# Gate logits from high and low parts: x split in two as the stationary side, the gate weight's two parts side by side as the moving side

## What was changed

The gate weight is split once into a high and a low part that stand side by side (`wg`, 128 x 16). The logits of a tile are now two fp32r matmuls, `x_hi` and `x_lo` as stationary sides, with the 16 columns of `wg` as moving side, accumulated in PSUM; VectorE then adds the two halves of 8 into `logit_sum` and takes the maximum from there. ScalarE's copy `xT` of each block goes; the logits wait for `x_lo`, and `x_lo` waits for `x_hi` alone.

```diff
+        wg = sb("wg", [P, 2, EXPERTS], F32R)
+        logit_sum = sb("logit_sum", [P, TILES, EXPERTS])
...
-        top_sum, top_rsum = (odd[:, n * TILES:(n + 1) * TILES] for n in (EXPERTS, EXPERTS + 1))
+        top_sum, top_rsum = (odd[:, n * TILES:(n + 1) * TILES] for n in (2 * EXPERTS, 2 * EXPERTS + 1))
...
             def x_high(a, par):
                 act.wait_ge(xT_psum, a + 1)
-                if first(a):
-                    act.activation(xT[:], even[:], ACT.Copy).then_inc(xT_ok, 1)
-                    round_off(x_hi[:, par, :], even[:], x_hi_ok)
-                else:
-                    round_off(x_hi[:, par, :], even[:], x_hi_ok)
-                    act.activation(xT[:], even[:], ACT.Copy).then_inc(xT_ok, 1)
+                round_off(x_hi[:, par, :], even[:], x_hi_ok)
...
+            act.wait_ge(wa_in, 32)
+            round_off(wg[:, 0], wa[:, 3 * D:], wg_hi_ok)
             tab_turned(0)
...
             def top_two(a):
+                dve.reduce_sum(logit_sum[:], odd[:, 0:2 * TILES * EXPERTS].rearrange("p (t h e) -> p t e h", h=2, e=EXPERTS),
+                               AX_X).then_inc(logit_sum_ok, 1)
+                dve.wait_ge(logit_sum_ok, a + 1)
                 for t in range(TILES):
-                    dve.max(top[:, t, :], odd[:, t * EXPERTS:(t + 1) * EXPERTS]).then_inc(top_ok, 1)
+                    dve.max(top[:, t, :], logit_sum[:, t, :]).then_inc(top_ok, 1)
...
+            low(wg[:, 1], wa[:, 3 * D:], wg[:, 0], wg_hi_ok, 1, wg_lo_ok)
             dve.wait_ge(k_psum, 1)
...
-                        low(x_lo[:, nxt], even[:], x_hi[:, nxt], xT_ok, a + 1, x_lo_ok)
+                        low(x_lo[:, nxt], even[:], x_hi[:, nxt], x_hi_ok, a + 1, x_lo_ok)
...
-            def logit(a):
-                te.wait_ge(xT_ok, a + 1)
+            def logit(a, par):
+
+                te.wait_ge(x_lo_ok, a + 1)
                 te.wait_ge(h_mid_ok, a + 1)
                 for t in range(TILES):
-                    tok_t = slice(t * P, (t + 1) * P)
-                    mm = te.matmul(odd[:, t * EXPERTS:(t + 1) * EXPERTS], xT[:, tok_t], wa[:, 3 * D:],
-                                   start=True, stop=True)
+                    tok_t, at = slice(t * P, (t + 1) * P), slice(t * 2 * EXPERTS, (t + 1) * 2 * EXPERTS)
+                    wg_flat = wg[:].rearrange("p h e -> p (h e)")
+                    te.matmul(odd[:, at], x_hi[:, par, tok_t], wg_flat, start=True, stop=False)
+                    mm = te.matmul(odd[:, at], x_lo[:, par, tok_t], wg_flat, start=False, stop=True)
                 mm.then_inc(logits, 1)
...
             x_turn(0)
-            logit(0)
+            te.wait_ge(wg_lo_ok, 1)
+            logit(0, 0)
...
                     if front_left and c == PE_AT["logits"]:
-                        logit(a)
+                        logit(a, nxt)
```

More of the change, by code:

```diff
@@ L253, in build @@
         attended, h_mid_ok = sem("attended"), sem("h_mid_ok")
-        xT_psum, xT_ok, x_hi_ok, x_lo_ok = sem("xT_psum"), sem("xT_ok"), sem("x_hi_ok"), sem("x_lo_ok")
+        xT_psum, x_hi_ok, x_lo_ok = sem("xT_psum"), sem("x_hi_ok"), sem("x_lo_ok")
+        wg_hi_ok, wg_lo_ok, logit_sum_ok = sem("wg_hi_ok"), sem("wg_lo_ok"), sem("logit_sum_ok")
         logits, top_ok, top_rel_ok, top_exp_ok, top_sum_ok, top_rsum_ok, gate_ok = (
```

## The computation

```python
def _L0_ffn_ref(x, Wg, W1, b1, W2, b2):
    logits = jnp.einsum('btd,de->bte', x, Wg)          # Wg: 128 x 8
    probs = jax.nn.softmax(logits, axis=-1)
    top_p, _top_i = jax.lax.top_k(probs, K)            # K = 2
    top_p = top_p / jnp.sum(top_p, axis=-1, keepdims=True)
    b2_sum = jnp.sum(b2, axis=0)
    out = jnp.zeros_like(x)
    for i in range(K):
        w_in = x * top_p[..., i:i + 1]
        h = jax.nn.gelu(jnp.einsum('btd,edf->ebtf', w_in, W1) + b1[:, None, None, :], approximate=False)
        out = out + jnp.einsum('ebtf,efd->btd', h, W2) + b2_sum
    return out
...
h = pe[x]
h = h + attention(layernorm(h), W, b)
h = h + ffn(layernorm(h), Wg, W1, b1, W2, b2)
```

## Baseline

| | |
|---|---|
| time, median of 3 | 912.83 us (912.63 to 912.97) |
| profiled execution | 911.56 us, span 909.8 us |
| TensorE matmul busy | 887.4 us (98%) |
| TensorE weight load busy | 603.0 us (66%) |
| VectorE busy | 831.6 us (91%) |
| ScalarE busy | 706.2 us (78%) |
| GpSimd busy | 630.5 us (69%) |
| chain that ended last | TensorE 95%, VectorE 2%, DMA 1%, GpSimd 1% |
| mean granted TensorE clock | 0.994 |

### One profiled run, no edit

How to read it: one execution, slowest core, us unless ns; L and a number is a source line. 1 busy time by engine, 2 the same in 40 slices (tenths; PEclk the granted TensorE clock), 3 DMA queues, 4 the chain that set the end, 5 groups by cost and what they waited for, 6 DMA issues and landing times.

```text
span 909.8 us, 10780 instructions
## 1 busy us (share of the span) xinstructions
PE 887.4 (98%) x3486; PEld 603.0 (66%) x3486; DVE 831.6 (91%) x1264; ACT 706.2 (78%) x818; POOL 630.5 (69%) x606
## 2 busy tenths in 40 slices
PE   6699999999999999999999999999999999999998
PEld 4466766667667666766667676666766766676664
DVE  5889989999998999999899998999999899999985
ACT  2568888787878878788787888878787887878884
POOL 3458768786776777577686766778577677746755
PEclk9889999999999999999999999999999999999999
DMA  7844352534525254343535425353452525424351
GB/s 230 179 97 98 73 125 61 129 78 93 104 63 116 66 127 93 70 107 68 128 70 115 103 61 117 68 126 74 94 105 67 125 53 128 92 47 88 68 101 35
DMA packets 42972, 87.32 MB, mean 96 GB/s; under 512 B 11886, under 2 KB 22130, under 8 KB 42915
## 3 DMA queue, kind: packets, MB, share of 16 engines
q0 software_dynamic: 18752, 66.33, 35.6%
q1 hardware_dynamic: 24162, 20.30, 7.7%
HBM read 29.47 MB, written 6.82 MB: 40 GB/s over the span
## 4 chain that ended last, share of the span: by engine, by line
PE 95%; DVE 2%; DMA 1%; POOL 1%; issue 1%; SPq 0%; ACT 0%; POOLq 0%
PE acc L900 36%; PE z L805 13%; PE z L807 13%; PE z L806 13%; PE acc L806 3%; PE acc L807 3%; PE acc L805 3%; PE even L812 2%; PE odd L863 1%; PE odd L847 1%; PE odd L849 1%; PE odd L848 1%; PE even L833 1%; PE odd L812 1%; POOL rows L366 1%; PE odd L833 1%
## 5 line engine op out<-in xcount | busy, mean ns | idle before, releaser
L498 ACT ACTIVATE ring<-ring,cols 128x1024 f32<-128x1024 f32 x512 | 573.6, 1144 | 154.2 <-DVE ring L687 152.4
L687 DVE TENSOR_TENSOR ring<-z,w_raw 128x1024 f32<-128x1024 f32 x512 | 604.3, 1214 | 39.4 <-DMA ring<-ring 16.3
L397 POOL TENSOR_TENSOR ring<-ring 128x512 f32<-128x512 f32 x320 | 445.3, 1434 | 197.3 <-ACT ring L498 109.6
L900 PE MATMUL acc<-ring,w_sb 128*128 128x512 f32 x768 | 391.1, 592 | 0.0
L805 PE MATMUL z<-x_hi,w_hi 128*128 128x512 f32 x512 | 336.4, 657 | 2.6 <-DVE ring L687 2.5
L807 PE MATMUL z<-x_hi,w_lo 128*128 128x512 f32 x512 | 203.1, 397 | 0.0
L806 PE MATMUL z<-x_lo,w_hi 128*128 128x512 f32 x512 | 202.9, 396 | 0.0
L900 PEld LDWEIGHTS acc<-ring,w_sb 128*128 128x128 f32 x768 | 145.0, 189 | 36.1 <-issue 2.6
L805 PEld LDWEIGHTS z<-x_hi,w_hi 128*128 128x128 f32 x512 | 98.0, 191 | 82.1 <-issue 58.4
L806 PEld LDWEIGHTS z<-x_lo,w_hi 128*128 128x128 f32 x512 | 98.2, 192 | 75.4 <-issue 71.8
L599 DVE TENSOR_TENSOR s_lo<-ring,s_hi 128x512 fp32r<-128x512 f32 x128 | 114.4, 894 | 7.8 <-ACT s_hi L462 7.8
(11 more groups left out here) (116 smaller groups left out, 554.8 us busy)
## 6 DMA issues: line engine op xcount, KB each, us to landing
ring<-ring POOLq DMA_DIRECT2D x96, 512.0 KB, 4.6
w_raw<-gate_by_token SPq DMA_DIRECT2D x15, 512.0 KB, 3.6
out_h<-w_raw SPq DMA_DIRECT2D x16, 256.0 KB, 2.3
row_q_k_v_by_id<-ring SPq DMA_DIRECT2D x5, 448.0 KB
w_raw<-in_L_ffn_W SPq DMA_DIRECT2D x1, 2048.0 KB, 8.5
rows<-row_q_k_v_by_id,ids_now POOLq DMA_INDIRECT x60, 4.1
ring<-in_L_tok_pe SPq DMA_DIRECT2D x2, 280.0 KB
row_q_k_v_by_id<-ring SPq DMA_DIRECT2D x5, 52.0 KB
```

The source lines that it names most:

```text
L397: pool.tensor_tensor(sum_slot(c), sum_slot(c), part_slot(c), ALU.add).then_inc(s_ok, 1)
L498: act.activation(both_slots(c), both_slots(c), ACT.Gelu, bias=b1_col[:, c:c + 1]).then_inc(g_ok, 1)
L687: dve.tensor_tensor(both_slots(c), both, gate_all[:, par], ALU.mult).then_inc(zs_ok, 1)
L900: mm = te.matmul(acc[par][:], w2_sb[:, c, :], sum_slot(c), **ends)
```

## Forecast, written ahead of the run

The prediction took TensorE to bound the kernel (busy 98% of the span). Its terms, -1 + 1.1 + 0.5, were summed to about +0.5 us, giving 913.2 us, no change, with a range of 910.4 to 917.5 us.

## On the chip

Run time went up by 0.52%.

The changed kernel takes 916.9 us (median of 5, 915.66 to 920.26) against 912.83 us (912.43 to 913.2) before: the ratio is 1.0052, 95% interval 1.0039 to 1.0065. It is slower by half a per cent, and its repeats lie 4.6 us apart where those of the kernel before lie 0.8 us apart. The span of the profiled execution, from its first to its last instruction, went from 909.8 to 912.8 us. Its time of 915.66 us lies 2.9 us above the span, and two others of the five lie 2.7 and 3.0 us above theirs, where the kernel before has 1.8 us (911.56 above 909.8). So about 1 us of these three times lies outside the span, and nothing here explains it.

What follows compares the result with a forecast made beforehand.

Steps and rivals of the forecast that it cites:

- Eight passes for eight, 0.88 us a block as before: On TensorE at the logits: eight new passes cost 0.88 us again, 0.11 a pass, taken for the 128-column weight load.
- passes at the 0.24 us spacing of the wide ones: Strongest way to slower: eight rounded passes on TensorE cost 1.9 us, 1.0 more in 15 blocks, 928 us; slower 0.28 overall.
- a load of half the length: On TensorE: if the new passes' weight load is half as long, the time is 906 us; chance of faster 0.17 overall.
- About 1 us back, because the pass behind the logits no longer follows fp32: On TensorE behind the logits: at best the slow fp32-to-rounded step goes, about 0.07 us x 15 = -1 us.
- The wait for x_lo, +1.1 us in the second block and +0.5 us later: Ahead of TensorE's logits: about +1.1 us in the second block, +0.5 from a later block or two, none where blocks run evenly.
- The first block's later logits vanish in a 4.38 us wait for gathered rows: In the prologue: logits come about 1 us later, hidden in TensorE's 4.38 us wait for gathered rows.
- VectorE's new reduction, 0.3 us a block in slack: On VectorE: one added reduction, about 0.2 us with its semaphore, at most 0.3 us a block, in slack.
- ScalarE loses a copy that nobody but the logits waited for: On ScalarE: the dropped copy had only the logits waiting for it; no term in the sum.

Runs made afterwards that it cites:

- The second trace of the changed kernel: The changed kernel unaltered, run again on the same chip as the run with logits one chunk later: 916.43 us (median of 6), ratio 1.0045.
- the one with later logits: The changed kernel with logits and what hangs on them (maximum, exponent, gates, gate rows) one chunk later: 914.8 us, ratio 1.002.

## Afterwards

### Why the prediction was wrong

The prediction was 913.2 us, no change; the kernel takes 916.9 us, 0.5% more than the 912.83 us before. The time lies within the range (910.4 to 917.5 us), but the forecast of no change missed.

The main cause is the new wait of the logits for x_lo, the low part of x that VectorE makes. Added alone to the kernel before, with everything else as it was, it took the time from 912.72 to 917.48 us. With the changed kernel's second matmul put on x_hi, so that nothing waits for x_lo, the time was 911.18 us.

What failed is the price of this wait in the sum. The forecast put it at 1.6 us, with nothing for the first block and nothing for the clock; the first traced execution of the changed kernel shows 2.9 us of idle time, the first block's wait costs about 0.9 us, and a fall of TensorE's clock behind a wait costs another 1.7 us in some executions. The sum's other term, 1 us back, came to 1.5 us, but not at the place that the forecast named. (The terms -1, +1.1 and +0.5 add up to +0.6 us, where the forecast says about +0.5; that decides nothing.)

- **Eight passes for eight, 0.88 us a block as before: right.** The new passes follow each other at 0.11 us and the stage takes 1.35 us, 1.36 us before. So eight fp32r passes with 16 moving columns cost what eight fp32 passes with 8 cost, which fits a spacing set by the weight load of 128 columns; no run changes that load. The Trainium skill, page "TensorE: Matmul & The Clock Gate", section "LDWEIGHTS (loading the stationary operand)", has a load take its number of columns over 1.2 GHz, 107 ns for 128; the loads of the logits agree in their spacing of 0.11 us, while the row of a single load lasts 0.19 us. Neither of the two other cases came, passes at the 0.24 us spacing of the wide ones (928 us) or a load of half the length (906 us).
- **About 1 us back, because the pass behind the logits no longer follows fp32: wrong, and near in size by luck.** That pass is still followed after 0.31 us instead of 0.24 us. Without the wait the kernel is 1.5 us faster than before all the same: blocks follow each other at 53.83 us instead of 53.97 us. But the 0.14 us are spread over the chunks of a block (0.04 us after 8 of them, 0.08 after 20, 0.14 after 32) and not found at the logits. Undisturbed blocks take 53.82 to 53.87 us in every trace with fp32r logits and 53.96 or 53.97 us in both with fp32 ones; what that comes from stays open.
- **The wait for x_lo, +1.1 us in the second block and +0.5 us later: right in kind, too small.** The second block's wait was 1.03 us. The later ones, in the third, sixth and ninth block, were 0.79, 0.85 and 0.19 us in the first trace, 1.83 us in place of 0.5 us. In all four blocks the scale ahead of x_lo on VectorE had waited 1.03 to 2.58 us for a DMA. The trace of the kernel before had the signs: in the third, sixth and ninth block x_lo ended 0.32 us after, 0.08 us before and 0.07 us after the logits began, where the remaining blocks, but for the first two, had more than 1 us to spare. Reading one late block and rounding the rest was the mistake.
- **What the wait does to the clock: missing from the sum.** With the wait alone, TensorE idled 1.03 us in the second block, and soon after it went on its granted clock stood at 0.50, 1.2 GHz in place of 2.4, for 3.4 us. About 1.7 us of that block's time go with it, more than the idle time itself. The second trace of the changed kernel shows it too, behind an idle time of 0.98 us; its first trace doesn't, behind one of 1.03 us, nor does the changed kernel without the reduction, behind 0.98 us.
- **The first block's later logits vanish in a 4.38 us wait for gathered rows: wrong.** Without waits in the other 15 blocks, keeping x_lo in the first one alone made the time 912.1 us against 911.18 us. About 0.9 us were left, with intervals that just overlap. In the kernel with the wait alone the first scale on VectorE began at 41.51 us, 40.43 us before, and the gathered rows let TensorE go on at 47.60 us, 47.12 us before. Less the idle time right ahead of them, the second block's logits come at 79.35 to 80.26 us in the five traces of kernels that have the first block's wait (the one with later logits left out), and at 78.47 and 78.65 us in the two of kernels without it. Which part of that is the later gather and which is TensorE's clock wasn't separated: from 47 to 60 us the mean granted clock was 0.88 in the kernel before, 0.83 with the wait alone and 0.78 in the changed kernel's first trace.
- **VectorE's new reduction, 0.3 us a block in slack: not settled.** It takes 215 ns. Without it the changed kernel took 915.18 us, 1.2 to 1.7 us less than with it, but the intervals overlap. With the wait for x_lo away it costs nothing that shows, so any price would go by way of VectorE being later with x_lo, which isn't shown.
- **ScalarE loses a copy that nobody but the logits waited for: not quite.** In the kernel before x_lo waited for that copy too. But no trace shows VectorE idle ahead of x_lo, before or after, so this changes no time that shows.

A rough sum for the two traced executions of the changed kernel starts from 911.18 us without waits and 0.92 us for the first block, 912.1 us. The first had 2.86 us of idle time ahead of the later logits, which gives 915.0 us; it took 915.66 us, or about 914.6 us with 1.8 us outside its span of 912.8 us, as the kernel before has. The second had 2.07 us of such idle time and one fall of the clock, 1.7 us, which gives 915.9 us; it took 915.77 us. The executions at the two medians (916.9 and 916.43 us) have no trace of their own, so their sums aren't known.

### What to carry to other kernels

When a consumer is moved from one producer to another, the price isn't in the new instruction but in where the new producer stands in its engine's program, and behind which waits; read its margin in every block, not in one. A margin of about 1 us is no margin where the instruction ahead can wait for a DMA (here 1.03 to 2.58 us). And where TensorE is the bottleneck, a hole can cost more than its length: here the clock fell behind an idle time of about 1 us in two of four traces and took 1.7 us more.

### What the runs showed of the hardware that was not expected

- A single idle time of about 1 us on a TensorE that was otherwise busy in the second block (0.98 to 1.03 us) was followed, about 2 us after work had resumed, by 3.4 us at a granted clock of 0.50 in two traces, and by none in two others. Behind the six idle times of 0.55 to 0.92 us in later blocks of these traces the clock stayed at 1.00. The Trainium skill, page "TensorE: Matmul & The Clock Gate", section "What's actually happening", knows two states, 1.2 and 2.4 GHz; the traces agree, with 0.50 and 1.00.
- In a row of passes with 128 stationary columns, fp32 passes with 8 moving columns and fp32r passes with 16 both follow each other at 0.11 us. An fp32 product is two such passes, so two fp32r products with twice the columns took its place at no cost on TensorE.
